# Attention phases: order of maxima from a reckoned clock, scores and values in turn, one reading of keys

## The edit

`body_plan` puts the two score units and the two value products of a macro step in turn: S, V, S, V. `merge_maxima` goes through the finished list with a model of three engine clocks and moves each M: it is held back (up to two at once) while the model has two banks not yet free, and taken ahead from up to 11 places later where they are free. The other steps keep their order. ScalarE reads the key unit once, into `kf`; GpSimd copies it to the first bf16 part and subtracts as before.

```diff
--- before.py
+++ after.py
@@ -233,15 +233,15 @@
         macros[-1] = macros[-1][:3] + (q,)
     main, costs = [], []
     for m, (s, units, _, _) in enumerate(macros):
-        main += [[(s, 0, t)] for t in units]
-        costs += [1.0] * len(units)
         prev, _, vals, ends = macros[m - 1]
         off = 0 if m else -1
-        group = [(prev, off, t) for t in vals]
+        values = [[(prev, off, t)] for t in vals]
         if ends is not None:
-            group += [(o, off, ("oev", ends)) for o in streams]
-        main.append(group)
-        costs.append(len(vals))
+            values[-1] += [(o, off, ("oev", ends)) for o in streams]
+        for x in range(2):
+            for group in [[(s, 0, t)] for t in units[x:x + 1]] + values[x:x + 1]:
+                main.append(group)
+                costs.append(1.0)
     for pos, group in spread(main, 0.0, 1.0, costs):
         marks += [(pos, item) for item in group]
 
@@ -345,9 +345,87 @@
 ACT_RING = ("S", "T", "xt", "q", "ctx", "k", "v", "Rt", "ot", "proj", "x2t", "h", "fc2")
 
 
+PE_WORK = {"S": 0.23, "T": 0.23, "V": 0.52, "M": 0.23, "xt": 0.37, "q": 0.6, "ctx": (1.02, 0.63), "k": (1.9, 1.22), "v": (1.98, 1.31), "Rt": 0.25,
+           "o": 0.6, "ot": 0.37, "proj": 0.64, "x2t": 0.43, "h": 1.92, "fc2": 1.98}
+ACT_WORK = {"S": 1.03, "T": 1.03, "oev": 0.39, "xt": 0.39, "q": 0.94, "ctx": (1.02, 0.65), "k": (1.05, 0.7), "v": (1.03, 0.86), "Rt": 0.37,
+            "ot": 0.48, "proj": 0.38, "x2t": 0.59, "h": 1.9, "fc2": 0.38, "tanh": 1.05}
+DVE_WORK = {"M": 1.26, "Rn": 1.15, "ln": 1.0, "ln2": 1.0, "cs": 0.9, "ca": 2.2, "gm": 1.21, "o": 0.65}
+SELF_WORK = 0.5
+LATENCY, SLACK = 0.2, 0.25
+MAX_LATE, MAX_EARLY = 2, 12
+
+
+class Clocks:
+
+    def __init__(self):
+        self.pe = self.act = self.dve = 0.0
+        self.a_free, self.d_free = [0.0] * RING_A, [0.0] * RING_D
+
+    def work(self, table, s, tok):
+        w = table.get(tok[0], 0.0)
+        if tok[0] in ("ctx", "k", "v"):
+            return (w[tok[1]] if s.has_ctx else SELF_WORK) if w else 0.0
+        return w
+
+    def banks_free(self):
+        return max(self.d_free[-RING_D], self.d_free[1 - RING_D])
+
+    def take(self, tok, s):
+        k = tok[0]
+        tail = k == "M" and s.units[tok[2]][0][2] < P
+        if k in ACT_RING:
+            self.pe = max(self.pe, self.a_free[-RING_A])
+        if k == "M":
+            self.pe = max(self.pe, self.banks_free())
+        if k == "o":
+            self.pe = max(self.pe, self.d_free[-RING_D])
+        self.pe += self.work(PE_WORK, s, tok) * (0.4 if tail else 1.0)
+        act, dve = self.work(ACT_WORK, s, tok), self.work(DVE_WORK, s, tok) * (0.45 if tail else 1.0)
+        if act:
+            self.act = (max(self.act, self.pe + LATENCY) if k != "tanh" else self.act) + act
+            if k in ACT_RING:
+                self.a_free.append(self.act)
+        if dve:
+            start = max(self.dve, self.pe + LATENCY) if k in ("M", "o") else self.dve
+            self.dve = start + dve
+            if k == "M":
+                self.d_free += [start + dve / 2, self.dve]
+            if k == "o":
+                self.d_free.append(self.dve)
+
+
+def merge_maxima(prog):
+
+    clocks, out, late, used = Clocks(), [], [], set()
+
+    def put(item):
+        clocks.take(item[0], item[1])
+        out.append(item)
+
+    for n, item in enumerate(prog):
+        if n in used:
+            continue
+        tok, s, i = item
+        if tok[0] == "M":
+            late.append(item)
+        while late and (clocks.banks_free() <= clocks.pe + SLACK or len(late) > MAX_LATE or (tok[0] == "Rn" and any(m[1] is s for m in late))):
+            put(late.pop(0))
+        if tok[0] == "M":
+            continue
+        if tok[0] in ("S", "T", "V", "k", "v", "h", "fc2", "ctx", "q") and not late and clocks.banks_free() <= clocks.pe + SLACK:
+            for m in range(n + 1, min(len(prog), n + 1 + MAX_EARLY)):
+                if m not in used and prog[m][0][0] in ("M", "kq", "Rn"):
+                    if prog[m][0][0] == "M" and prog[m][0][1:] != (0, 0):
+                        used.add(m)
+                        put(prog[m])
+                    break
+        put(item)
+    return out
+
+
 def attention_phase(nc, nm, streams, cols_d, rows_d, ident_d, late_x, fill_late):
 
-    PROG = stage_list(streams, late_x)
+    PROG = merge_maxima(stage_list(streams, late_x))
     na, nd, ns, nv, no, out_before, values_before = {}, {}, {}, {}, {}, {}, {}
     for tok, s, i in PROG:
         if tok[0] in ACT_RING:
@@ -451,7 +529,7 @@
             s.ln_st, s.ln_p, s.x_ln = sem(f"{m}_ln_stats"), sem(f"{m}_ln_small"), sem(f"{m}_x_ln")
             s.c_st, s.c_p, s.c_ln = sem(f"{m}_ctx_stats"), sem(f"{m}_ctx_small"), sem(f"{m}_c_ln")
             s.q_r, s.q_mid, s.q_sp = sem(f"{m}_q_rest"), sem(f"{m}_q_mid"), sem(f"{m}_q_split")
-            s.k_r, s.k_mid, s.k_sp = sem(f"{m}_k_rest"), sem(f"{m}_k_mid"), sem(f"{m}_k_split")
+            s.k_hi, s.k_r, s.k_mid, s.k_sp = sem(f"{m}_k_high"), sem(f"{m}_k_rest"), sem(f"{m}_k_mid"), sem(f"{m}_k_split")
             s.q_st, s.k_st = sem(f"{m}_q_stacked"), sem(f"{m}_k_stacked")
             s.m_neg, s.m_bf, s.m_hl = sem(f"{m}_max_neg"), sem(f"{m}_max_bf"), sem(f"{m}_max_hi_lo")
             s.m_st = [sem(f"{m}_max_stacked0"), sem(f"{m}_max_stacked1")]
@@ -734,8 +812,7 @@
                     act.wait_ge(a_full, N + 1)
                     if i and tok[1] == 0:
                         act.wait_ge(s.k_st, i * 16 * 12)
-                    act.activation(s.kf[:, at:at + width], src[:, 0:width], ACT.Identity, bias=w.bk[:])
-                    act.activation(s.ksp[:, 0, at:at + width], src[:, 0:width], ACT.Identity, bias=w.bk[:]).then_inc(a_free, 1)
+                    act.activation(s.kf[:, at:at + width], src[:, 0:width], ACT.Identity, bias=w.bk[:]).then_inc(a_free, 1)
                 elif k == "v":
                     t0, cnt = s.groups[tok[1]]
                     act.wait_ge(a_full, N + 1)
@@ -831,7 +908,11 @@
                     t0, cnt = s.groups[tok[1]]
                     part = slice(t0 * P, min(s.keys, (t0 + cnt) * P))
                     pool.wait_ge(a_free, a_done(tok, s, i))
+                    if i and tok[1] == 0:
+                        pool.wait_ge(s.k_st, i * 16 * 12)
                     done = len(s.groups) * i + tok[1] + 1
+                    pool.tensor_copy(s.ksp[:, 0, part], s.kf[:, part]).then_inc(s.k_hi, 1)
+                    pool.wait_ge(s.k_hi, done)
                     pool.tensor_tensor(s.kf[:, part], s.kf[:, part], s.ksp[:, 0, part], ALU.subtract).then_inc(s.k_r, 1)
                     pool.wait_ge(s.k_r, done)
                     pool.tensor_copy(s.ksp[:, 1, part], s.kf[:, part]).then_inc(s.k_mid, 1)
```

## The program it belongs to

```python
q = _heads(xn @ q_w + q_b)                       # (B, 16, 256, 8)
kv = (context @ kv_w + kv_b).reshape(B, S, 2, H, HD)   # S = 1601
k = kv[:, :, 0].transpose(0, 2, 1, 3)
v = kv[:, :, 1].transpose(0, 2, 1, 3)
attn = jax.nn.softmax(jnp.einsum('bhnd,bhsd->bhns', q, k) * SCALE, axis=-1)
o = jnp.einsum('bhns,bhsd->bhnd', attn, v)
x = x + (o.transpose(0, 2, 1, 3).reshape(B, N, D) @ ca_proj_w + ca_proj_b)
```

## Baseline

| what | value |
|---|---|
| time, median of 3 | 5643.75 us |
| profiled execution: own time, span | 5643.74 us, 5642.0 us |
| TensorE busy | 4780.1 us (85%) |
| VectorE busy | 4091.3 us (73%) |
| ScalarE busy | 3681.7 us (65%) |
| GpSimd busy | 1579.2 us (28%) |
| mean granted TensorE clock | 0.959 |
| one reduction of a full bank (L615, pb) | 626 ns |
| one exponential of a unit (L694, pb) | 1025 ns |
| one matmul of M, 512 columns (L953, pb) | 391 ns (from 2500 to 5400 us) |

### Profiler output for the unedited kernel

One profiled execution on the slowest core, in us unless ns is written; L12 is line 12 of the kernel. 1 busy time (PEld: TensorE's weight loads), 2 busy tenths in 40 slices (PEclk: granted clock), 3 DMA queues, 4 the chain that ended last, 5 costly groups with the idle time before them and its releaser, 6 DMA issues.

```text
span 5642.0 us, 123219 instructions
## 1 busy us (share of the span) xinstructions
PE 4780.1 (85%) x47956; PEld 2291.1 (41%) x47956; DVE 4091.3 (73%) x8997; ACT 3681.7 (65%) x5027; POOL 1579.2 (28%) x2211
## 2 busy tenths in 40 slices
PE   4688888888888588867888888888888898888887
PEld 2233433433443367742333333333434343333333
DVE  3588888878878244446888888888778777777774
ACT  1377777777776444424777777777777777777666
POOL 3333343343241100123223223232222323222221
PEclk8699999999999899977999999999999999999998
DMA  2211211211210111111112121111211111111110
GB/s 51 66 47 52 63 44 51 63 44 50 59 38 24 43 32 32 32 28 58 52 50 62 52 64 53 51 55 51 65 52 57 43 54 43 57 40 51 40 45 7
DMA packets 362975, 271.11 MB, mean 48 GB/s; under 512 B 47911, under 2 KB 325002, under 8 KB 362396
## 3 DMA queue, kind: packets, MB, share of 16 engines
q1 hardware_dynamic: 362396, 263.23, 16.3%
HBM read 86.96 MB, written 12.78 MB: 18 GB/s over the span
## 4 chain that ended last, share of the span: by engine, by line
PE 33%; DVE 10%; ACT 7%; issue 4%; POOL 1%; SPq 0%; DMA 0%; ACTq 0%; POOLq 0%
PE pb_obank L940 12%; PE pb_dbank L953 8%; DVE pb_c_maxs L615 7%; ACT pb_probs L694 5%; PE pb_aunit L916 4%; PE pb_aunit L987 2%; PE pb_aunit L994 2%; PE pb_aunit L979 1%; DVE pb_z_maxs L615 1%; PE pb_aunit L1027 1%; PE pb_dbank L1001 1%; PE pb_aunit L1021 1%; PE pb_aunit L970 1%; ACT pb_c_ksp L738 1%; PE pb_aunit L924 0%
## 5 line engine op out<-in xcount | busy, mean ns | idle before, releaser
L615 DVE TENSOR_REDUCE pb_c_maxs<-pb_dbank 128x1 f32<-128x512 f32 (+1 forms) x3584 | 2042.1, 626 | 592.5 <-PE pb_dbank L953 580.4
L694 ACT ACTIVATE pb_probs<-pb_aunit 128x1024 f32<-128x1024 f32 (+1 forms) x1792 | 1756.2, 1025 | 475.8 <-PE pb_aunit L916 378.9
L615 DVE TENSOR_REDUCE pa_c_maxs<-pa_dbank 128x1 f32<-128x512 f32 (+1 forms) x1792 | 1023.6, 625 | 307.9 <-PE pa_dbank L953 304.9
L694 ACT ACTIVATE pa_probs<-pa_aunit 128x1024 f32<-128x1024 f32 (+1 forms) x960 | 945.8, 1025 | 267.2 <-PE pa_aunit L916 185.6
L953 PE MATMUL pb_dbank<-pb_c_kst,pb_c_qst 62*128 62x512 bf16 (+1 forms) x4096 | 897.8, 343 | 153.7 <-DVE pb_c_maxs L615 91.5
L940 PE MATMUL pb_obank<-pb_probs,pb_c_vaug 128*9 128x256 f32 x13312 | 890.7, 382 | 6.0 <-ACT pb_probs L694 5.8
L916 PE MATMUL pb_aunit<-pb_c_qst,pb_c_kst 64*128 64x256 bf16 x6144 | 600.2, 273 | 53.4 <-ACT pb_probs L694 22.0
L953 PEld LDWEIGHTS pb_dbank<-pb_c_kst,pb_c_qst 62*128 62x128 bf16 x4096 | 253.3, 93 | 804.0 <-DVE pb_c_maxs L615 589.8
L953 PE MATMUL pa_dbank<-pa_c_kst,pa_c_qst 62*128 62x512 bf16 (+1 forms) x2048 | 453.3, 347 | 74.7 <-DVE pa_c_maxs L615 36.3
L940 PE MATMUL pa_obank<-pa_probs,pa_c_vaug 128*9 128x256 f32 x6656 | 450.7, 386 | 1.3 <-ACT pa_probs L694 1.2
L940 PEld LDWEIGHTS pb_obank<-pb_probs,pb_c_vaug 128*9 128x9 f32 x13312 | 276.2, 90 | 371.8 <-issue 178.0
(11 more groups left out here) (475 smaller groups left out, 6537.5 us busy)
## 6 DMA issues: line engine op xcount, KB each, us to landing
pb_c_kst<-pb_c_ksp SPq DMA_DIRECT2D x384, 200.1 KB
pa_c_kst<-pa_c_ksp SPq DMA_DIRECT2D x192, 200.1 KB
pb_c_cin<-in_ctx SPq DMA_DIRECT2D x32, 768.0 KB
pa_c_cin<-in_ctx SPq DMA_DIRECT2D x16, 768.0 KB
moe_cin<-in_ctx SPq DMA_DIRECT2D x16, 768.0 KB
pb_c_qst<-pb_c_qsp SPq DMA_DIRECT2D x384, 32.0 KB
pa_z_qst<-pa_z_qsp SPq DMA_DIRECT2D x192, 32.0 KB
pa_z_kst<-pa_z_ksp SPq DMA_DIRECT2D x192, 32.0 KB
```

The lines of the kernel that those rows point to most:

```text
L615: dve.tensor_reduce(dst, dbank[N % RING_D][:, 0:cnt * width].rearrange("p (s c) -> p s c", s=cnt), AX.X, ALU.max).then_inc(d_free, 1)
L694: act.activation(probs[u % RING_P][0:rows].rearrange("p a i q -> p (a i q)"), src[0:rows, :], ACT.Exp, scale=HD ** -0.5).then_inc(a_free, 1)
```

## Forecast, written ahead of the run

No engine was taken as full; they wait in turn, with TensorE becoming full first. 5644 us minus 220 us for the maxima, key reading included and alternation at nothing, gave 5424 us, range 5260 to 5580.

## On the chip

Faster: a run takes 1.2% less time than it did.

The kernel takes 5574.27 us (median of 4 runs, 5571.4 to 5584.76) beside 5642.72 us before: ratio 0.9883, 95% interval 0.9866 to 0.99. It is faster, but by 68 us and not by the 220 us that were forecast.

The account below looks back on a forecast made before the run.

Parts of the forecast that it names:

- No engine is full: In both attention phases TensorE is busy 86 and 87%, VectorE 73 and 79%; VectorE's 1159 us idle leaves room.
- A quarter of 885 us is recovered: Reordered maxima in the attention phases recover about 220 us of VectorE's 885 us waiting for TensorE's banks.
- the single reading lies inside it: Reading keys once removes a 1.11 us ScalarE step per large group; its gain is within the 220 us.
- The alternation counts as nothing on balance: Score units and value products in turn: value products 0.1 to 0.3 us short, ScalarE fed evenly; net zero.
- If it costs, then by TensorE waiting 0.25 us for ScalarE: Strongest opposing case: such waits in about 1400 alternation steps cost 350 us, giving about 5770 us; slower had chance 0.10.

## Review

### Why the result is a third of what was predicted

The forecast was 5424 us; the kernel takes 5574 us. The main cause of the measured outcome is this: the order of the maxima with the single reading of keys brings 214 us, and the alternation of score units and value products takes 146 us of them back, as TensorE changes more often between two shapes of matmul. In what follows an M is a step that computes scores for the row maxima, which VectorE reduces; a score unit feeds ScalarE's exponentials; a value product multiplies these by the values; and "two and two" is the old placing, two score units and then two value products.

- *No engine is full, and VectorE's idle time can be filled.* Right. With the two edits and without the alternation the kernel takes 5428.5 us (ratio 0.9623). VectorE's waits for TensorE fell from 885 to 581 us.
- *A quarter of 885 us is recovered, about 220 us, because TensorE becomes full first; the single reading lies inside it.* The size came out, 214 us, but the quarter was a guess, and the agreement is in part luck. TensorE did not become full (86% busy): its idle time fell by 112 us, and its busy time by 93 us, which was not foreseen, as the matmuls of the Ms ran side by side more often (those of 512 columns in the later phase, `pb`, were busy for 703.4 us instead of 813.8). The parts were not told apart beforehand: the order alone brings 135 us, the single reading alone nothing (ratio 1.0003), and the reading on top of the order 79 us. With the maxima ordered, TensorE had stood 67 us for the second reading.
- *The alternation counts as nothing on balance, a value product being short of its exponential by 0.1 to 0.3 us and ScalarE being fed more evenly.* This step failed. Alone the alternation makes the kernel before 218 us slower (ratio 1.0384), and with the other edits it costs 146 us. It had no term for what a change between value products and score units costs TensorE, about 0.2 us for each further run of value products. Nor was ScalarE fed better: its waits for score units in `pb` rose from 346 to 479 us.
- *If it costs, then by TensorE waiting 0.25 us for ScalarE in each of about 1400 steps, 350 us.* That is not how most of it comes about. Waits of value matmuls for ScalarE did grow, from 16 to 148 us, but its matmuls' other waits for ScalarE in the two attention phases shrank from 266 to 86. TensorE's idle time is 717 us with the alternation and 750 us without, and its busy time for the same 47956 matmuls is 166 us larger. With value products one step later, when their waits for exponentials are almost gone (5 us instead of 80), the kernel with the alternation takes 5594 us, no less.

What it is instead: a value product is matmuls with 9 columns of weights, side by side in four strips of TensorE's columns; a score matmul has 64 rows and 128 columns. Two value products together take 0.99 us, a lone one 0.55 us, and a score unit takes 0.32 us ahead of a value product and 0.22 us ahead of an M: 0.21 us for each further run of value products. A small matmul of zeros between the two value products costs nothing that can be measured when it is 9 columns wide (ratio 1.0008 with 960 of them). When it is shaped like a score matmul, the stretch from the first value product to the end of the second grows by 0.22 us, from 0.99 to 1.21 us; the kernel with 960 of these, and 640 more for opening and closing the sums, is 198 us slower (ratio 1.0349). The Trainium skill, page "TensorEngine Tiling (Array Packing)", section "Tiling Modes", says that changing the tiling mode, not just the tile, drains TensorE. The two runs agree with it in their cost, 0.22 us for the wide matmul and nothing for the narrow one.

The count fits with the alternation. In the list of steps the runs of value products (one or more without another TensorE step between) number 1466 before, 2664 with the alternation alone, 1967 with two and two and the maxima ordered, and 2660 after. So 218 us over 1198 more runs is 0.18 us each, and 146 us over 693 more is 0.21 us each. It also shows why the alternation cost less after the maxima were ordered: some of the moved Ms had already split pairs of value products.

The order of the maxima pays for such splits too. It makes 501 more runs, and the busy time of all value matmuls goes from 1485 us before to 1589 us with the order alone, 0.21 us a run; the alternation adds 0.19 us a run to the kernel before and 0.20 us on top of the other two edits. The order is faster all the same, as the busy time of its Ms and TensorE's waits fall by more. Whether an order that moves Ms without splitting value products would be faster still was not tried.

What stays open: when the kernel with the alternation and the one with two and two both get their value products one step later, the gap between them is 76 us and not 146 (5594 and 5518 us), though the counts are 2603 and 1932, so 0.11 us for each of 671 more runs. The delay changed the order in other ways too, and cost two and two 89 us. Also untried is the wait of a value product for ScalarE's copy of the value bank before it: it takes 68 us in the kernel after and nothing with two and two, and the delay left it as it was (70 us). Some part of the 146 us may be such waits or effects of order; the shape change is shown as a cost of the right size, not as its only part.

### What to carry to other kernels

On an engine that is nearly full, an interleaving that looks smoother in the dependencies can cost more than the waits it removes: count how often TensorE changes between narrow, strip-packed matmuls and full-width ones, and keep each kind together. Busy time that grows for an unchanged number of matmuls, while idle time in sum does not, is a sign of it. Look at it by kind of matmul: the ordered maxima lowered TensorE's busy time by 93 us in all, while that of the value matmuls rose by about 100. And test each edit of a bundle alone and with the others: here one was worth 0 us alone and 79 us behind another, and one cost more than half of what the rest had gained.

### What the runs showed of the hardware

- A change from the four-strip value matmuls to a 64 by 128 one and back costs 0.22 us on TensorE (1.21 us instead of 0.99 us); the load of the wide weights starts 0.43 us after the last narrow load has ended.
- A change between float32 and bf16 matmuls of the same strip width and all 128 rows costs nothing that can be measured: 960 such matmuls, 1920 changes, 4 us on 5643 us (ratio 1.0008, 0.9999 to 1.0017).
- Two value products in succession overlap: 0.99 us for two, 0.55 us for one, at a granted clock of 0.97 to 1.00 in 600 us stretches of `pb`.
